# Two steps of VectorE exchanged in the loop that builds the relation table of a GNN layer (one core, fp32)

## The chip, the cores and the metric

One core of a Trainium2 chip runs the whole program. The metric is the time of one execution on the device in microseconds (us). The engines are TensorE (PE in the rows, PEld for its weight loads), VectorE (DVE), ScalarE (ACT), GpSimd (POOL) and SyncE (SP, which only issues transfers). Each works through its own list of instructions in order and waits on semaphores for the others.

## The reference

Two layers over 2500 nodes of 256 features and 42500 edges. Each layer is a graph convolution plus a linear attention, then a mixture of experts. The change lies in the first part of the first one:

```python
xn = _layernorm(x, axis=-1)
W = jnp.einsum('rb,bio->rio', comp, basis)          # 8 relations, 256 x 256 each
H = jnp.einsum('ni,rio->nro', xn, W)                # 2500 x 8 x 256
msg = H[src, etypes]                                # one row of H for each edge
agg = jax.ops.segment_sum(msg, dst, num_segments=2500)
```

The kernel writes H to memory as a table and later gathers one row of it for each edge. So that the sum over `dst` becomes a product with a one-hot matrix, it first gives each edge a slot, sorted by the tile of its destination.

## The kernel before, in words

The nodes are cut into T = 20 tiles of 128. The function `slots_and_front` does two things side by side, tile by tile, for t = 0 to 19; everything else in the program comes after it, behind a barrier of all engines.

The table. `products(t)` on TensorE (line 716) multiplies the turned tile t by the weights of all eight relations: four parts q = 0 to 3 of 512 columns, each into a PSUM bank of its own, 16 matmul records in all. ScalarE copies part q to `h_out[:, q, :, 0]`, rounded to a shorter format (line 655). `low_part(t, q)` on VectorE (line 551) subtracts that copy from the PSUM bank and writes the remainder beside it. SyncE then stores the part (lines 312 and 313). There is one PSUM bank and one part of `h_out` for each q: `products(t + 1)` waits for part q at `h_rest`, which `low_part(t, q)` raises, and ScalarE's copy of tile t + 1 waits until the store of tile t's part q has landed (`h_stored`).

The edges' records. `hots(t, t % 2)` on VectorE (lines 542 to 546) makes the one-hot operands of tile t's edges: three operations of 1536 elements a partition and twelve of 352, into one of two buffers. `records(t)` on TensorE (line 725) multiplies them, 24 matmuls of 352 columns, and adds to two PSUM banks over all tiles. `hots(g)` for g of 2 and more begins with a wait for `hot_used` to reach g - 1, that is, for `records(g - 2)`, which read the same buffer. `records(t)` waits for `hot_ready` of `hots(t)`.

The order in which TensorE takes the work: `products(0)`, and then for each t `products(t + 1)` and `records(t)`. VectorE, before: `low_part(t - 1, 0..3)` and `hots(t)` for each t, and `low_part(19)` at the end. Two small pieces stand between: at t = 3 one operation on `tile_of` (line 593), and at t = 16 the constants of a later stage (`scales`, `mixing_constants`, lines 556 to 581).

Beside this, GpSimd issues 100 indirect scatters of single values (line 382) through its own DMA queue, and then three gathers. The loop's end is `records(19)` with two closing matmuls (line 755), after which VectorE turns the sums into gather indices (lines 599 to 611).

Of the kernel before, what the change touches and what calls it, by code (L numbers as in the profile page):

```python
# [148 lines left out]
def slots_and_front(nc, io, st):  # L149

    with ExitStack() as ctx:
# [262 lines left out]
        def _(dve):  # L414
# [123 lines left out]
            def hots(g, u):  # L538
                if g >= 2:
                    dve.wait_ge(hot_used, g - 1)  # L540
                wide = [EP, P, PW]
                link(dve.tensor_tensor(lo_rec[:, u, 1], st.iota_h[:, :, :], st.slot_lo[:, g:g + 1, :].broadcast_to(wide), ALU.is_equal))
                link(dve.tensor_tensor(lo_rec[:, u, 0], lo_rec[:, u, 1], st.rec_hi[:, g:g + 1, :].broadcast_to(wide), ALU.mult))
                link.inc(dve.tensor_tensor(lo_rec[:, u, 1], lo_rec[:, u, 1], st.rec_lo[:, g:g + 1, :].broadcast_to(wide), ALU.mult))
                for j in range(PC):
                    last = dve.tensor_scalar(hi_hot[:, u, j], column[0:EP, :], st.slot_hi[:, g * CB + j:g * CB + j + 1], None, ALU.is_equal)
                last.then_inc(hot_ready, 1)

            def low_part(t, q):
                dve.wait_ge(h_copied, 4 * t + q + 1)  # L550
                dve.tensor_tensor(h_out[:, q, :, 1].bitcast(F32R), p_h[:, q].rearrange("p (r d) -> p r d", r=2), h_out[:, q, :, 0],  # L551
                                  ALU.subtract).then_inc(h_rest, 1)

            def scales():
                scale = float(DH) ** 0.25
                link.inc(dve.memset(st.cvec[:, 0:H], scale))
                link.inc(dve.memset(st.cvec[:, H:], 1.0))
                link.inc(dve.memset(st.gvec[:, H:], scale))
                link(dve.tensor_scalar(st.gvec[:, 0:H], st.temp[:, :], scale * scale, None, ALU.mult))

            def mixing_constants():
                scale = float(DH) ** 0.25
                turn_b, sel = st.turn_b, st.sel
                link(dve.memset(st.w_f[:, :], 1.0 / N))
                link.inc(dve.memset(st.w_f[P - DH:, CH - 2:CH - 1], 0.5 / N))
                link(dve.memset(st.w_f[0:DH, CH - 1:], scale ** 2 / N))
                link.inc(dve.tensor_copy(st.ident_b[:, :], st.ident[:, :]))
                link.inc(dve.memset(sel[:, :, :], 0.0))
                for k in range(3):
                    part = slice(k * DH, (k + 1) * DH)  # L570
                    for c in range(2):
                        link.inc(dve.tensor_copy(turn_b[part, c * DH:(c + 1) * DH], st.ident[part, part]))
                dve.wait_ge(dv, link.base + link.k)
                ext = turn_b[:, :]
                a = ext.ap
                shifted = bass.AP(ext.tensor, ext.offset + DH // 2 + 1, [a[0], [1, SHIFTS], [1, DH]])
                link.inc(dve.tensor_copy(sel[0:3 * DH, 0].rearrange("p (j e) -> p j e", e=DH),
                                         ext[:, 0:DH].unsqueeze(1).broadcast_to([3 * DH, P // DH, DH])))
                link.inc(dve.tensor_copy(sel[0:3 * DH, 1:CH].rearrange("p c (j e) -> p (c j) e", e=DH), shifted))
                link.inc(dve.tensor_copy(sel[0:3 * DH, CH, DH:DH + DH // 2], ext[:, DH // 2:DH]))  # L580
                link(dve.memset(sel[3 * DH:, CH, 0:DH], 1.0))

            for t in range(T):
                for q in range(4):
                    if t:
                        low_part(t - 1, q)
                hots(t, t % 2)
                if t == SQ_AT + 4:
                    scales()
                    mixing_constants()  # L590
                if t == 3:
                    dve.wait_ge(tiles_found, 1)
                    link(dve.tensor_scalar(st.tile_of[:, 0:NSLOT], p_x[0:1, 1, 0:NSLOT], -1.0, None, ALU.add))
# [2762 lines left out]
```

## Time and profile before

| what | value |
|---|---|
| time, median of 3 runs | 2177.57 us (2175.35 to 2180.71) |
| profiled execution | 2180.71 us, its span 2178.7 us |
| around the span | 2.0 us |
| busy: TensorE, VectorE, ScalarE, GpSimd | 1936.8, 1336.8, 795.2, 991.9 us |
| granted TensorE clock over the span | 0.943 |

A row of the timeline gives the start in us from the span's start, the length, the engine, the line of the kernel, what is written from what, the shapes and the number of instructions in the row; in brackets stands the idle time of the engine before it, and what ended it. Matmuls of one row overlap, so that the step from one row's start to the next says more than the length of a row. A granted clock of 1.00 is 2.4 GHz and 0.50 is 1.2 GHz. The stage of the change lies from 67 to 299 us.

### The profile page before, as it was taken

To read this page: it belongs to the slowest core of one execution; us is meant where nothing else is said; L and a number is where in the kernel's file an instruction comes from. 1 tells how busy PE (TensorE), PEld (TensorE's weight loads), DVE (VectorE), ACT (ScalarE), POOL (GpSimd) and SP (SyncE) were. 2 spreads that over 40 slices of the span, in tenths; PEclk is the share of its full clock that TensorE was granted. 3 is DMA by queue.
4 is the path that set the end of the run, shared out by engine and by line. 5 is a ranking of instruction groups with operands and counts; after the bars stand their busy time and mean duration, and the time that the engine had idled before them with its cause. 6 is when DMAs were issued, how large, how long until landed. Compare 5 with 4: busy or idle time off the path is not lost. (4 is left out here: it accounts for less than half of the span.)

```text
span 2178.7 us, 29767 instructions
## 1 busy us (share of the span) xinstructions
PE 1936.8 (89%) x8938; PEld 1258.0 (58%) x8938; DVE 1336.8 (61%) x2919; ACT 795.2 (37%) x2043; POOL 991.9 (46%) x1029
## 2 busy tenths in 40 slices
PE   4899969788889898499976999999999899999999
PEld 2455645343344446399943767676778656656565
DVE  7777846788788885433255888888897712121211
ACT  3122224243333323144335655555552322333322
POOL 6677327566667660233175777777763300000000
PEclk6799989899999999599978999999999999999999
DMA  4599757566656760722146887778873000000000
GB/s 127 110 190 204 217 218 227 162 172 188 192 166 192 188 191 30 238 70 74 55 143 194 240 253 226 229 229 225 217 224 119 1 0 11 0 10 10 1 10 9
DMA packets 138388, 302.93 MB, mean 139 GB/s; under 512 B 27615, under 2 KB 74342, under 8 KB 138102
## 3 DMA queue, kind: packets, MB, share of 16 engines
q0 software_dynamic: 63792, 197.79, 31.9%
q1 hardware_dynamic: 74438, 103.23, 16.8%
q8 instruction: 74, 1.21, 0.2%
q14 instruction: 84, 0.69, 0.1%
HBM read 239.20 MB, written 61.63 MB: 138 GB/s over the span
## 5 line engine op out<-in xcount | busy, mean ns | idle before, releaser
L908 POOL DMA_INDIRECT rows<-h_table,row_rel x352 | 343.1, 975 | 220.8 <-issue 97.4
L2665 PE MATMUL p_ag<-rows_g,oh_g 128*128 128x260 f32 x1408 | 367.7, 409 | 37.1 <-DVE rows_g L2416 30.3
L2302 POOL DMA_INDIRECT rows_g<-g_table,row_src x352 | 335.1, 952 | 138.3 <-issue 104.2
L2665 PEld LDWEIGHTS p_ag<-rows_g,oh_g 128*128 128x128 f32 x1408 | 253.9, 197 | 118.5 <-issue 65.6
L3032 DVE SCALAR_TENSOR_TENSOR x<-p_yf,cw_f,x 128x256 f32<-128x256 f32 (+1 forms) x160 | 66.4, 477 | 281.4 <-PE p_yf L3192 281.4
L2416 DVE TENSOR_TENSOR rows_g<-rows_g,p_e 128x2048 f32<-128x2048 f32 x88 | 200.3, 2276 | 0.2 <-ACT p_e L2518 0.2
L716 PE MATMUL p_h<-w_rel,xT_f 128*128 128x512 f32 x320 | 147.3, 610 | 16.5 <-DVE h_out L551 13.6
L382 POOL DMA_INDIRECT slot_table<-rec_f,dst_i x100 | 130.9, 1309 | 55.8 <-issue 55.8
L1069 DVE TENSOR_TENSOR fT<-a_sb,p_sel 128x512 f32<-128x512 f32 x200 | 127.6, 680 | 38.2 <-PE p_sel L1343 37.9
L3192 PE MATMUL p_yf<-f,h_f 128*128 128x256 f32 (+1 forms) x640 | 148.5, 386 | 0.8 <-ACT h_f L3084 0.8
L3142 PE MATMUL p_1f<-qT,f 128*128 128x512 f32 (+1 forms) x320 | 142.6, 589 | 0.5 <-ACT qT L3060 0.5
L3084 ACT ACTIVATE h_f<-p_2f,par_b,par_g 128x512 f32<-128x512 f32 (+1 forms) x80 | 61.4, 767 | 221.4 <-PE p_2f L3163 221.4
L3163 PE MATMUL p_2f<-h_f,f 128*128 128x512 f32 (+1 forms) x320 | 140.7, 582 | 0.4 <-DVEq L2979 0.4
L3192 PEld LDWEIGHTS p_yf<-f,h_f 128*128 128x128 f32 (+1 forms) x640 | 119.6, 191 | 24.3 <-issue 6.2
L1291 PEld LDWEIGHTS p_agg<-rows,oh 128*128 128x128 f32 x704 | 93.4, 191 | 52.4 <-issue 44.3
L1291 PE MATMUL p_agg<-rows,oh 128*128 128x256 f32 x704 | 117.1, 306 | 6.5 <-DVE x L985 6.5
L655 ACT CAST h_out<-p_h 128x512 fp32r<-128x512 f32 x80 | 46.9, 587 | 182.9 <-DMA h_table<-h_out 115.3
L1353 PE MATMUL p_y<-fT,kvs 128*64 128x512 f32 x400 | 110.8, 633 | 3.0 <-DVE fT L1069 2.9
L716 PEld LDWEIGHTS p_h<-w_rel,xT_f 128*128 128x128 f32 x320 | 60.6, 195 | 91.5 <-issue 75.6
L2392 DVE TENSOR_TENSOR acc<-acc,p_ag 128x520 f32 x127 | 87.6, 690 | 40.5 <-PE p_ag L2665 39.7
L2497 ACT ACTIVATE away_g<-iota,dloc 128x128 f32<-128x128 f32 x352 | 111.1, 386 | 0.0
L1842 POOL DMA_INDIRECT xg<-xn_table,from_tok x47 | 53.7, 1143 | 124.1 <-PE p_xg L1926 98.6
(513 smaller groups left out, 3531.2 us busy)
## 6 DMA issues: line engine op xcount, KB each, us to landing
h_table<-h_out SPq DMA_DIRECT2D x80, 512.0 KB, 7.1
where_g<-d_table SPq DMA_DIRECT2D x88, 128.0 KB, 4.4
w<-in_L_ffn_W SPq DMA_DIRECT2D x16, 512.0 KB, 9.6
y_table<-yb_g SPq DMA_DIRECT2D x47, 128.0 KB, 1.7
rows<-h_table,row_rel POOLq DMA_INDIRECT x352, 3.7
rows_g<-g_table,row_src POOLq DMA_INDIRECT x352, 4.4
g_table<-row SPq DMA_DIRECT2D x20, 260.0 KB, 2.3
f<-in_L_ffn_W SPq DMA_DIRECT2D x16, 256.0 KB, 6.0
```

What stands on the lines that cost most here:

```text
L382: pool.indirect_dma_start(st.slot_cells, bass.IndirectOffsetOnAxis(ap=dst_i[:, at:at + 1], axis=0), rec_f[:, at:at + 1], None).then_inc(sc ...
L716: last = pe.matmul(p_h[:, q], st.xT_f[:, t % XR, k * P:(k + 1) * P], st.w_rel[:, k, q * 512:(q + 1) * 512], start=k == 0, stop=k == K - 1)
L908: pool.indirect_dma_start(rows[:, r, j].rearrange("p c d -> p (c d)"), None, st.h_rows, bass.IndirectOffsetOnAxis(ap=st.row_rel[:, at:at + ...
L1069: dve.tensor_tensor(fT[:, n % 3, i], a_sb[:, q % 2, i], p_sel[:, i], ALU.mult).then_inc(f_ready, 1)
L1291: last = pe.matmul(p_agg[:, k % 3, at:at + D], oh[:, s % RING, j].bitcast(F32R), rows[:, r, j, c].bitcast(F32R), start=j % w == 0 and c == ...
L2302: pool.indirect_dma_start(rows[:, r, j], None, st.g_table, bass.IndirectOffsetOnAxis(ap=st.row_src[:, at:at + 1], axis=0)).then_inc(gather ...
L2416: dve.tensor_tensor(feats, feats, ex.unsqueeze(3).broadcast_to([P, BATCH, H, HID1]), ALU.mult).then_inc(msg_ready, 1)
L2497: last = nc.scalar.activation(away[:, s % 2, j], st.iota[:, :], ACT.Abs, bias=st.dloc[:, at:at + 1], scale=-1.0)
L2665: last = pe.matmul(p_a[:, k % NS, h, 0:HALF], oh[:, r, j], rows[:, r, j, h * HALF:(h + 1) * HALF], start=j % w == 0, stop=j % w == w - 1)
L3142: last = pe.matmul(p_1[:, s, 0:cols(n)], st.f1[:, e, k, s * P:(s + 1) * P], st.xnT[:, k, at:at + cols(n)], start=k == 0, stop=k == K - 1)
L3163: last = pe.matmul(p_2[:, s, 0:cols(n)], st.f2[:, e, k, s * P:(s + 1) * P], h1[:, n % 2, k, 0:cols(n)], start=k == 0, stop=k == K - 1)
L3192: last = pe.matmul(p_y[0:r, m % 2, j], h2[:, n % 2, s, j * P:j * P + r], st.f3[:, n % NE, s], start=s == 0, stop=s == K - 1)
```

## The change

In the body of VectorE's loop `hots(t)` moves ahead of the four `low_part(t - 1, q)`. No instruction is added or taken away, and no other engine's list changes.

```diff
             for t in range(T):
+                hots(t, t % 2)
                 for q in range(4):
                     if t:
                         low_part(t - 1, q)
-                hots(t, t % 2)
                 if t == SQ_AT + 4:
                     scales()
                     mixing_constants()
```

VectorE at the start of the loop, before: `hots(0)`, `low_part(0)`, `hots(1)`, `low_part(1)`, `hots(2)`. L546 closes a `hots`, L551 is a `low_part`, and the names in brackets are the semaphores that the instruction waits for.

```order
L546 TENSOR_SCALAR wide_hot<-column,slot_hi 125x352 x12
L551 TENSOR_TENSOR h_out<-p_h,h_out 128x2x256 [waits h_copied] x4
L542 TENSOR_TENSOR lo_rec<-iota_h,slot_lo 125x1536
L543 TENSOR_TENSOR lo_rec<-lo_rec,rec_hi 125x1536 [waits dv]
L544 TENSOR_TENSOR lo_rec<-lo_rec,rec_lo 125x1536 [waits dv]
L546 TENSOR_SCALAR wide_hot<-column,slot_hi 125x352 x12
L551 TENSOR_TENSOR h_out<-p_h,h_out 128x2x256 [waits h_copied] x4
L542 TENSOR_TENSOR lo_rec<-iota_h,slot_lo 125x1536 [waits hot_used]
```

The difference at the same place: the four `low_part(0)` no longer stand between `hots(0)` and `hots(1)`.

```order
 L544 TENSOR_TENSOR lo_rec<-lo_rec,rec_lo 125x1536 [waits dv]
 L546 TENSOR_SCALAR wide_hot<-column,slot_hi 125x352 x12
-L551 TENSOR_TENSOR h_out<-p_h,h_out 128x2x256 [waits h_copied] x4
 L542 TENSOR_TENSOR lo_rec<-iota_h,slot_lo 125x1536
 L543 TENSOR_TENSOR lo_rec<-lo_rec,rec_hi 125x1536 [waits dv]
```

From here on each `low_part(t)` stands behind `hots(t + 1)`, where it stood ahead of it. At the end of the loop two of them follow each other:

```order
 L544 TENSOR_TENSOR lo_rec<-lo_rec,rec_lo 125x1536 [waits dv]
 L546 TENSOR_SCALAR wide_hot<-column,slot_hi 125x352 x12
-L551 TENSOR_TENSOR h_out<-p_h,h_out 128x2x256 [waits h_copied] x4
+L551 TENSOR_TENSOR h_out<-p_h,h_out 128x2x256 [waits h_copied] x8
 L599 TENSOR_SCALAR v_f<-p_c 128x352 [waits rec_ready,table_cleared]
 L600 TENSOR_TENSOR v_f<-v_f,p_s 128x352 [waits dv]
```

The last `hots` now stands ahead of `low_part(18)` and `low_part(19)`. TensorE's list is the same before and after. Here is its turn from `records(0)` to `products(2)` and on to `records(1)`:

```order
L725 MATMUL p_s<-wide_hot,lo_rec 128x352
L716 MATMUL p_h<-w_rel,xT_f 128x512 [waits h_rest,xT_in2]
L716 MATMUL p_h<-w_rel,xT_f 128x512
L716 MATMUL p_h<-w_rel,xT_f 128x512 [waits h_rest]
L716 MATMUL p_h<-w_rel,xT_f 128x512
L716 MATMUL p_h<-w_rel,xT_f 128x512 [waits h_rest]
L716 MATMUL p_h<-w_rel,xT_f 128x512
L716 MATMUL p_h<-w_rel,xT_f 128x512 [waits h_rest]
L716 MATMUL p_h<-w_rel,xT_f 128x512
L725 MATMUL p_c<-wide_hot,lo_rec 128x352 [waits hot_ready]
```

`records(t - 1)` is followed at once by `products(t + 1)` and its first wait for `h_rest`; `records(t)` stands behind it. On the mixing constants: they still stand ahead of `hots(17)`, and `low_part(15)` is now ahead of them.

## Rows read from the trace of the kernel before

**Rows 1.** The page: busy time, and busy tenths and clock in 40 slices.

```profile
PE 1936.8 (89%) x8938; PEld 1258.0 (58%) x8938; DVE 1336.8 (61%) x2919; ACT 795.2 (37%) x2043; POOL 991.9 (46%) x1029
PE   4899969788889898499976999999999899999999
PEclk6799989899999999599978999999999999999999
```

**Rows 2.** Windows, TensorE alone: stretch, length, busy (count), clock, DMA share, GB/s.

```profile
94.80:263.80 169.00, 159.66 (x601) 1.00 0.89 198
274.20:284.70 10.50, 10.50 (x42) 1.00 0.52 205
```

**Rows 3.** Waits from 75 to 300 us: engine and line, releaser, total, times, longest.

```profile
ACT h_out L655 <- DMA h_table<-h_out: 115.3, 51, 5.6
DVE h_out L551 <- ACT h_out L655: 36.4, 21, 4.2
PE p_h L716 <- DVE h_out L551: 13.6, 10, 4.3
DVE lo_rec L542 <- PE p_s L725: 10.6, 8, 2.2
```

**Rows 4.** Timeline of VectorE: hots(0) to the start of low_part(2).

```profile
74.95 0.96 DVE L542 TENSOR_TENSOR lo_rec<-iota_h,slot_lo 125x1536 f16<-125x1536 f16 x1
80.91 2.47 DVE L551 TENSOR_TENSOR h_out<-p_h,h_out 128x512 fp32r<-128x512 f32 x4
94.83 0.96 DVE L542 TENSOR_TENSOR lo_rec<-iota_h,slot_lo 125x1536 f16<-125x1536 f16 x1 [2.21 <-PE p_s L725]
100.78 1.87 DVE L551 TENSOR_TENSOR h_out<-p_h,h_out 128x512 fp32r<-128x512 f32 x3
```

**Rows 5.** Timeline of TensorE: products(0), products(1), records(0), products(2), records(1).

```profile
71.24 1.98 PE L716 MATMUL p_h<-w_rel,xT_f 128*128 128x512 f32 x4 [2.37 <-DVEq L504]
73.72 3.70 PE L716 MATMUL p_h<-w_rel,xT_f 128*128 128x512 f32 x8 [0.49 <-DVEq L504]
81.73 9.48 PE L716 MATMUL p_h<-w_rel,xT_f 128*128 128x512 f32 x16 [4.31 <-DVE h_out L551]
91.05 0.31 PE L725 MATMUL p_c<-wide_hot,lo_rec 125*128 125x352 f16 x1
94.63 7.03 PE L716 MATMUL p_h<-w_rel,xT_f 128*128 128x512 f32 x16
101.50 0.32 PE L725 MATMUL p_c<-wide_hot,lo_rec 125*128 125x352 f16 x1
```

**Rows 6.** Windows of one us, TensorE alone, around its first wait.

```profile
77.00:78.00 1.00, 0.42 (x1) 1.00 0.12 2
79.00:80.00 1.00, 0.00 (x0) 0.85 0.12 2
86.00:87.00 1.00, 1.00 (x3) 0.74 1.01 394
592.00:593.00 1.00, 0.55 (x1) 0.50 0.74 197
598.00:599.00 1.00, 1.00 (x5) 0.74 0.17 66
```

**Rows 7.** Timeline of VectorE late in the loop, and GpSimd's scatters by line.

```profile
259.10 0.07 DVE L556 MEMSET cvec<- 128x8 f32 x1
261.67 2.48 DVE L551 TENSOR_TENSOR h_out<-p_h,h_out 128x512 fp32r<-128x512 f32 x4
264.07 0.95 DVE L542 TENSOR_TENSOR lo_rec<-iota_h,slot_lo 125x1536 f16<-125x1536 f16 x1
269.57 2.68 DVE L551 TENSOR_TENSOR h_out<-p_h,h_out 128x512 fp32r<-128x512 f32 x4
L382 POOL DMA_INDIRECT slot_table<-rec_f,dst_i x100: 1182/1236/1884, 67.3 to 236.0; - x100
```

**Rows 8.** Timeline: the last two records, the loop's end, and the last index.

```profile
291.59 0.32 PE L725 MATMUL p_c<-wide_hot,lo_rec 125*128 125x352 f16 x1
295.17 0.31 PE L725 MATMUL p_c<-wide_hot,lo_rec 125*128 125x352 f16 x1
299.32 0.53 DVE L599 TENSOR_SCALAR v_f<-p_c 128x352 f32<-128x352 f32 x1 [6.16 <-PE p_s L755]
```

**Rows 9.** Line 313, the stores of the table: time from issue to landing.

```profile
DMA to landing us min/median/max: 2.6/7.1/14.6
```

## The prediction

> **What bounds the kernel now.** I read the page first: TensorE is busy for 89% of the span, the most of any engine [rows 1]. The slices are 54.5 us long, and the stage of the change (67 to 299 us) lies in the second to the sixth, where TensorE has 8 to 9 tenths (6 in the sixth, which also holds the start of the next stage): it leads here too. Then the windows: from 274.2 to 284.7 us TensorE is busy for all of one round, at the full clock, and over the longer stretch from 94.8 to 263.8 us for 159.66 of 169 us [rows 2]. So a tile costs what TensorE needs for its products and records. The starts of products(1) and (2) and of the records behind them give that round: 94.63 to 101.50 us is 6.87 us for the 16 products, and 91.05 to 94.63 us is 3.58 us for the 24 records [rows 5], together 10.45. Then the waits: ScalarE waits 115.3 us for stores to land, which costs TensorE only the 13.6 us of its own waits for VectorE [rows 3]. VectorE needs 5.95 us for a hots (94.83 to 100.78) and 2.47 for four low parts [rows 4], some 8.4 of 10.45 us, and does it beside TensorE. From the first row of records(0) to that of records(18) 200.54 us pass (91.05 to 291.59) [rows 5, 8], 11.14 a round.
>
> **The change part by part.** Same instructions, same cyclic order on VectorE (low, hots, low, hots), but the hots between low_part(t - 1) and low_part(t) has another number: hots(t + 1) in place of hots(t). Two buffers hold these operands, so it waits for records(t - 1) in place of records(t - 2). TensorE's list is products(t), records(t - 1), products(t + 1), and products(t) itself waits for low_part(t - 1). The added wait therefore closes a ring in which the two engines take turns:
>
> records(t - 1) end, then hots(t + 1), then low_part(t), then products(t + 1), then records(t), then hots(t + 2).
>
> Queued behind the waiting hots are low_part(t), for which TensorE waits at products(t + 1), and SyncE's stores. Its price by rows:
>
> - hots: 5.95 us, from its start to that of the low part [rows 4].
> - From the start of the first low part to the first product: 0.82 us (80.91 to 81.73) [rows 4, 5]. The other three low parts go ahead of TensorE's four parts, at 0.6 us against 1.7 each, and are hidden.
> - products: 6.87 us at the full clock. But TensorE will have stood still for 5.95 + 0.82, some 6.8 us. The row for that is products(1): after a wait of 4.31 us it takes 9.32 us to the first record (81.73 to 91.05) [rows 5]. The reason is in the windows: TensorE worked until 77.4, the clock fell from 2.4 to 1.2 GHz within 79 to 80 us, still in the wait, and came back within 86 to 87 us, 4.8 us after the work had begun [rows 6]. I take 9.32, since the new wait is longer than this one and has nothing in it.
> - records: 3.78 us (91.05 to the start of the released hots at 94.83) [rows 4, 5].
>
> Sum: 5.95 + 0.82 + 9.32 + 3.78 = 19.87 us a round. Once the scatters have been issued (by 236 us), a hots takes 5.50 us (264.07 to 269.57) [rows 7] and a round 19.42.
>
> Start: hots(0) runs 74.95 to 80.9 as before. hots(1) follows and moves low_part(0) to 86.85, products(1) to 87.7 (a wait of 10 us ahead of it, so again slow), records(0) to 97.0, and its release to 100.8 us. It was 94.83 [rows 4].
>
> Rounds: 18, with hots(2) to hots(19). The first seven begin before 236 us: 7 x 19.87 = 139.1. Eleven more: 11 x 19.42 = 213.6. So records(18) ends at 100.8 + 139.1 + 213.6 = 453.5 us. In the trace it ends at 291.59 + 3.78 = 295.4 us [rows 8]. From there on all is as before: records(19) has its operands and follows at once, and low_part(19) and its store are done beside it. Difference: 453.5 - 295.4 = **158.1 us**.
>
> Hidden, and by what: the operation on tile_of and the constants of t = 16 now fall into VectorE's wait for records, which lasts 9.32 + 3.78 less the low parts, some 10 us; the constants need 2.6 us (259.10 to 261.67) [rows 7]. The stores: the copy of part q in the next round must be done one round, 19.87 us, after the low part of the same q; the slowest landing is 14.6 us [rows 9] and a copy takes 0.6, so ScalarE's 115.3 us of waits go. Nothing is gained by that, as they are no longer on the path. The scatters end no later than before, the transfers being spread thinner.
>
> The profiled execution took 2180.7 us, so it would take 2338.8. It is the slowest of the three runs shown, 3.1 us above the median, and against the median the time is 2177.6 + 158.1 = 2335.7. I say 2336 us.
>
> Bounds of the one cost that the trace shows only in few places: the clock's return. Below: it is never lost, and products take 6.87. Above: it came back 4.8 us after work began in the row used, and some 6.1 us after at 592 us (592.45 to 598.5), where the work was sparser [rows 6]. Half of it is the loss: 2.4 and 3.1 us. Over 19 products that is at most 0.6 x 19 = 11 us more, 2348.
>
> **The rivals.**
>
> *The clock does not fall, or only seldom.* Then a round is 5.95 + 0.82 + 6.87 + 3.78 = 17.42 us, and 16.97 after the scatters; start 98.35, eight rounds 139.4 and ten 169.7, end at 407.4, so 112.0 us more: 2290 us. For it: behind a wait of 2.37 us at 71.24 us four records took 1.98 us, the fast pace [rows 5]. Against: the 4.31 us wait [rows 5]. The trace has the fall and the return around one wait [rows 6], and here the loop makes that wait again in each round. The Trainium skill ("TensorE: Matmul & The Clock Gate", section "What's actually happening") says of the clock's ramp that it costs under 1% of a typical kernel's span. By that rule at most some 22 us would come on top of this case, about 2311. The trace so far is on the other side: it has 2.45 us of loss for one wait, and the new order has 19 of them, 46.6 us or 2.1% of the span.
>
> *The clock stays at 1.2 GHz all through.* The products would be twice 6.87 us and the records at most twice 3.58, so 10.5 us on a round of 17.42: 28 us, some 190 us above the case before, near 2480. Against: in the row at 81.73 us the clock came back within the products, and the new bursts are as dense and longer.
>
> *Stores or scatters become the bound.* If landings grew beyond 18 us in the seven scattering rounds, ScalarE's copies would hold the low parts. At 20 us it is 1.5 to 2 us a round, 10 to 14 in all: 2348. Against: half the bytes per us; for: the DMA share is 0.89 even now [rows 2].
>
> *The new wait is as well hidden as the old one.* VectorE waits for records today too, 8 times, 10.6 us in all [rows 3], with no cost to TensorE. Then only the start is late, 6 us: 2184. It would be so if something other than hots released products(t + 1), and nothing does.
>
> *Faster: the operands made a tile ahead take VectorE out of TensorE's way.* In the 18 rounds TensorE lost 200.5 - 18 x 10.45 = 12.4 us. If VectorE, once free of hots, met each copy the moment it is made, these would go, less 6 us at the start: 2177.6 - 12.4 + 6.0 = 2171 us. This decides if records(t - 1) is done when low_part(t - 1) is. Against: TensorE has the whole products(t) in between, which cannot start before that low part.
>
> **How the numbers follow.** The forecast 0.82, no fall of the clock 0.06, clock low throughout 0.02, DMA as bound 0.05, hidden wait 0.02, faster 0.03. A time within 0.3% (6.5 us, about what a measurement of this kernel tells from no change) is the hidden wait alone. Slower: 0.95, the same 0.02, faster 0.03. The range reaches from just below the case without a fall of the clock, 2287, to 2358, which is the upper bound of the clock (2348) with some 10 us of late stores on it.
>
> **What would show it.** In the new trace: (1) TensorE idle some 6.8 us ahead of nearly each product from the second on, released by the low part (line 551), and in the view of waits 18 of them, about 122 us in all, and one of 10 us. (2) VectorE's first operation of hots (line 542) waiting for records (line 725) about 10 us, 18 times. (3) The clock below 1.00 in each round, and products of about 9.3 us. (4) ScalarE's wait for stores almost gone. (5) The loop's end (line 599) near 457 us in place of 299.32 [rows 8], and everything behind it shifted by that and unchanged. I am wrong if the round is not near 19.9 us, by the clock if it is 17.4, or if hots(t + 1) starts right behind the low part.

## The result, and the profile after

| what | before | after |
|---|---|---|
| median | 2177.64 us (2175.35 to 2180.71, 4 runs) | 2336.69 us (2332.98 to 2340.45, 4 runs) |
| ratio to before, 95% interval | | 1.073 (1.0702 to 1.0756) |
| profiled span, granted TensorE clock | 2178.7 us, 0.943 | 2336.1 us, 0.914 |

The kernel became 159 us slower. The busy times of the page hardly say where: TensorE has 45.6 us more of it, the others none. The slices do. The stage of the change now fills the second to the eighth slice (of 58.4 us each), and in all of them TensorE has 6 tenths, with a clock of 7, and 8 in the last (the page of the kernel after; the rows of before are in [rows 1]).

```profile
PE 1982.4 (85%) x8938; PEld 1271.4 (54%) x8938; DVE 1333.4 (57%) x2919; ACT 794.8 (34%) x2043; POOL 986.4 (42%) x1029
PE   5666666687888898977997789999998989999999
PEclk6777777888999999987997989999999989999999
```

The waits from 75 to 470 us of the kernel after, as in [rows 3]: engine and line, releaser, total, times, longest.

```profile
DVE lo_rec L542 <- PE p_s L725: 204.7, 18, 12.0
PE p_h L716 <- DVE h_out L551: 126.8, 19, 9.3
ACT h_out L655 <- DMA h_table<-h_out: 17.9, 2, 15.0
DVE h_out L551 <- ACT h_out L655: 7.0, 4, 2.8
```

The first two are the two halves of the ring. VectorE's hots wait for TensorE's records 18 times, once for each of hots(2) to hots(19), where they waited 10.6 us in all. TensorE's products wait for the low part 19 times. The two waits that filled the list before, for stores and for copies, are nearly gone, and nothing was gained by it.

VectorE's timeline of the kernel after shows two full rounds; it answers to [rows 4].

```profile
80.80 0.94 DVE L542 TENSOR_TENSOR lo_rec<-iota_h,slot_lo 125x1536 f16<-125x1536 f16 x1
86.81 2.46 DVE L551 TENSOR_TENSOR h_out<-p_h,h_out 128x512 fp32r<-128x512 f32 x4
100.88 0.96 DVE L542 TENSOR_TENSOR lo_rec<-iota_h,slot_lo 125x1536 f16<-125x1536 f16 x1 [11.61 <-PE p_s L725]
106.90 2.46 DVE L551 TENSOR_TENSOR h_out<-p_h,h_out 128x512 fp32r<-128x512 f32 x4
121.16 0.96 DVE L542 TENSOR_TENSOR lo_rec<-iota_h,slot_lo 125x1536 f16<-125x1536 f16 x1 [11.80 <-PE p_s L725]
435.50 0.96 DVE L542 TENSOR_TENSOR lo_rec<-iota_h,slot_lo 125x1536 f16<-125x1536 f16 x1 [11.49 <-PE p_s L725]
459.42 0.53 DVE L599 TENSOR_SCALAR v_f<-p_c 128x352 f32<-128x352 f32 x1 [6.16 <-PE p_s L755]
```

From the release of hots(2) at 100.88 to that of hots(19) at 435.50 us there are 17 rounds: 19.68 us each. The loop ends at 459.42, where it ended at 299.32 us [rows 8], 160.1 us later. Behind it the profiled execution of the kernel after has 1876.7 us and that of the one before 1879.4 us: nothing there became slower.

TensorE's timeline of the kernel after, for [rows 5]:

```profile
107.72 9.82 PE L716 MATMUL p_h<-w_rel,xT_f 128*128 128x512 f32 x16 [6.88 <-DVE h_out L551]
117.38 0.32 PE L725 MATMUL p_c<-wide_hot,lo_rec 125*128 125x352 f16 x1
127.96 9.94 PE L716 MATMUL p_h<-w_rel,xT_f 128*128 128x512 f32 x16 [6.60 <-DVE h_out L551]
137.74 0.32 PE L725 MATMUL p_c<-wide_hot,lo_rec 125*128 125x352 f16 x1
```

And windows of one us of TensorE alone, for [rows 6]: stretch, length, busy (count), clock, DMA share, GB/s.

```profile
102.00:103.00 1.00, 0.00 (x0) 0.98 0.12 2
103.00:104.00 1.00, 0.00 (x0) 0.50 0.00 0
107.00:108.00 1.00, 0.28 (x1) 0.50 0.12 2
113.00:114.00 1.00, 1.00 (x4) 0.90 1.02 328
```

TensorE stops at about 100.8. The clock is down to 1.2 GHz from 103 us on and back at 2.4 GHz only in the window from 113 us, some 5.5 us after the products began (0.90 is the mean of that window, so that the step falls near 113.2). From 107.72 to 117.38 they take 9.66 us where the undisturbed ones took 6.87.

### The profile page after: what moved, and what is told of

It is laid out like the page before. It is cut to its first block and busy times, and to the rows that moved or that the text cites. A ratio compares the mean times of both kernels' runs of the same rounds, so it can differ in the third digit from the quotient of the medians.

```text
span 2336.1 us, 29767 instructions
## 1 busy us (share of the span) xinstructions
PE 1982.4 (85%) x8938; PEld 1271.4 (54%) x8938; DVE 1333.4 (57%) x2919; ACT 794.8 (34%) x2043; POOL 986.4 (42%) x1029
## 5 line engine op out<-in xcount | busy, mean ns | idle before, releaser
L716 PE MATMUL p_h<-w_rel,xT_f 128*128 128x512 f32 x320 | 192.8, 769 | 129.2 <-DVE h_out L551 126.8
L716 PEld LDWEIGHTS p_h<-w_rel,xT_f 128*128 128x128 f32 x320 | 78.1, 252 | 234.2 <-issue 228.8
L382 POOL DMA_INDIRECT slot_table<-rec_f,dst_i x100 | 126.0, 1260 | 47.0 <-issue 47.0
L542 DVE TENSOR_TENSOR lo_rec<-iota_h,slot_lo 125x1536 f16<-125x1536 f16 x20 | 19.2, 958 | 204.9 <-PE p_s L725 204.7
```

The source lines that it names most:

```text
L382: pool.indirect_dma_start(st.slot_cells, bass.IndirectOffsetOnAxis(ap=dst_i[:, at:at + 1], axis=0), rec_f[:, at:at + 1], None).then_inc(sc ...
L716: last = pe.matmul(p_h[:, q], st.xT_f[:, t % XR, k * P:(k + 1) * P], st.w_rel[:, k, q * 512:(q + 1) * 512], start=k == 0, stop=k == K - 1)
```

## The experiments

The kernel before was timed again beside each group on its chip: 2186.05 us with the first four, 2171.3 with the next four, 2168.63 with two more and 2167.2 with the last two. So the ratios are what to compare, and for large differences the loop's end in each profile too (the start of the first operation on `v_f`, 299.32 us before and 459.42 after). For small ones that end is no measure: e7_qk, which takes the same time as the kernel before, ends its loop at 287.34 us in its profile.

The theory is the ring of the prediction: the wait of hots(t + 1) for records(t - 1) makes VectorE and TensorE take turns, and the turns cost the clock. The main rival is that the low parts simply stand behind a longer piece of work on VectorE, so that TensorE gets them late whatever the buffers are.

**A third buffer** (e1_three), on the order after the change. The sizes of the buffers and the index in `records` follow suit and are not shown:

```diff
-                if g >= 2:
-                    dve.wait_ge(hot_used, g - 1)
+                if g >= 3:
+                    dve.wait_ge(hot_used, g - 2)
...
-                hots(t, t % 2)
+                hots(t, t % 3)
...
-        h_out = sb("h_out", [P, HQ, R // HQ, 2, D])
+        h_out = st.qk[:, 0:2 * R * D].rearrange("p (q r c d) -> p q r c d", q=HQ, r=R // HQ, c=2)
```

> The order after the change, with three buffers for the one-hot operands in place of two (hots(g) waits for records(g - 3)); to make room, h_out lies in memory that is unused in this stage. Theory (the new wait of hots(t + 1) for records(t - 1) closes a ring of VectorE and TensorE): the wait is gone, a round is back at 10.5 to 11.1 us, only the start is 6 us late: 2171 to 2184 us. Rival (low parts behind a hots delay TensorE whatever the buffers are): rounds stay near 19.7 us and the time near 2335 us.

Measured: 2188.82 us, a ratio of 1.0017 (0.9994 to 1.004), the loop's end at 307.98 us. The time lies above the 2171 to 2184 us expected, but so does the kernel before beside it, 2186.05 us; the ratio lies within what was expected. The whole loss is gone but for some us, with the order of the change left as it is. Of the waits of this kernel from 75 to 300 us the one on the records is down from 204.7 to 5.2 us:

```profile
DVE lo_rec L542 <- PE p_s L725: 5.2, 3, 2.2
```

The rival falls: a low part behind a hots costs by itself at most some 9 us (the upper end of the interval), of which some 6 were expected at the start. What costs is what the hots waits for.

**One buffer, old order** (e3_one), on the kernel before (`records` reads buffer 0 too):

```diff
-                if g >= 2:
-                    dve.wait_ge(hot_used, g - 1)
+                if g >= 1:
+                    dve.wait_ge(hot_used, g)
...
-                hots(t, t % 2)
+                hots(t, 0)
```

> The order before the change, with one buffer for the one-hot operands: hots(t) waits for records(t - 1). Theory (the new order makes the second buffer useless, since the ring is that of one buffer): the same rounds as after the change, 2333 to 2340 us. Rival (the order of low part and hots costs by itself): the old order stays fast, 2178 to 2200 us.

Measured: 2341.91 us, a ratio of 1.0721 (1.0676 to 1.0765), the loop's end at 463.26 us. The old order with one buffer has the same loss as the new order with two. Its waits from 75 to 470 us show the same pair:

```profile
DVE lo_rec L542 <- PE p_s L725: 218.5, 19, 12.0
PE p_h L716 <- DVE h_out L551: 124.2, 19, 9.0
```

So the change took the second buffer out of use without touching it. The loop's end is 3.8 us later than that of the kernel after: in this order the constants of t = 16 stand between a hots and the low part behind it, and TensorE's wait there is 8.99 us.

**The clock by itself** (e2_fill), on the kernel after: 40 matmuls on constants fill TensorE's waits ahead of 16 of the products.

```diff
+FILL = 40
...
+                if 2 <= t < T - 2:
+                    for _ in range(FILL):
+                        pe.matmul(p_x[:, 0, 0:NSLOT], before[0:EP, :], st.iota_s[0:EP, :], start=True, stop=True)
```

> The order after the change, and 40 matmuls of 352 columns on constants behind each of records(2) to records(17), into a PSUM bank that is free then: some 6 us of extra work of TensorE, inside its wait of 6.4 to 6.8 us. Theory (the ring's products are slow because the clock falls in each wait): the clock stays at 2.4 GHz, 16 of the products take 6.9 us in place of some 9.4, and the time is 16 x 2.5 = 40 us shorter, 2297 us. Rival (the products are slow for another reason, or the extra work gets in their way): 2336 us or more.

Measured: 2298.52 us, 1.5 us from the 2297 expected, a ratio of 1.0524 (1.048 to 1.0567), the loop's end at 419.27 us, 40.15 us earlier than that of the kernel after. Two of the rounds in TensorE's timeline:

```profile
146.72 7.10 PE L717 MATMUL p_h<-w_rel,xT_f 128*128 128x512 f32 x16 [0.93 <-DVE h_out L552]
164.22 7.11 PE L717 MATMUL p_h<-w_rel,xT_f 128*128 128x512 f32 x16 [0.85 <-DVE h_out L552]
```

The round is 17.50 us, the products last 7.1 (a row's length; they were 9.82 and 9.94), and the windows of this kernel have the full clock throughout the stretch:

```profile
146.00:236.00 90.00, 85.40 (x405) 1.00 0.47 133
236.00:400.00 164.00, 160.23 (x770) 1.00 0.35 132
```

More work made the kernel some 40 us faster, which splits the loss. The 16 products concerned gave back 40 us. In the kernel after, all 19 products that follow a wait take 178.9 us to their first records, 48.4 us more than 19 x 6.87, and 2.45 of these were lost before the change too. So some 46 of the 160 us are the clock, and the other 114 the engines' turns. For a better kernel it is no way, since without the ring there is nothing to fill.

**One operation of hots done twice**, after the change (e4_dup_after) and before it (e5_dup_before):

```diff
-                link(dve.tensor_tensor(lo_rec[:, u, 1], st.iota_h[:, :, :], st.slot_lo[:, g:g + 1, :].broadcast_to(wide), ALU.is_equal))
+                for _ in range(2):
+                    link(dve.tensor_tensor(lo_rec[:, u, 1], st.iota_h[:, :, :], st.slot_lo[:, g:g + 1, :].broadcast_to(wide), ALU.is_equal))
```

> The order after the change, with the first operation of every hots (line 542, 0.98 us from its start to the next one's) done twice. Theory (every hots lies on the ring): 20 x 0.98 = 19.6 us longer than the kernel after, 2356 us where the kernel before takes 2177.6. Rival (TensorE or the stores bound the rounds after the change, and VectorE has time to spare): 2336 to 2338 us.

> The order before the change, with the same operation done twice. Theory (before the change hots runs beside TensorE, except hots(0), for which products(1) wait): 1 us longer, 2179 us. Rival (VectorE is on the path before the change too): up to 19.6 us longer, 2197 us.

Measured after the change: 2352.14 us, 1.0835 (1.0804 to 1.0865), the loop's end at 475.80, 16.4 us later; 19.6 were expected. By the ratios it is some 23 us, with intervals that leave 10 to 35 open: the times do not tell 16.4 from 19.6, and the shortfall is a reading of two profiles. Before the change: 2174.99 us, 1.0037 (1.0016 to 1.0058), that is 3.5 to 12.6 us where 1 was expected and the rival had 19.6. After the change the hots is on the path. Before it, it is mostly hidden, but not as wholly as my 8.4 of 10.45 us a round made it. With two operations VectorE has 9.4 of 10.45, and from 75 to 300 us it waited 20.5 us for copies where it had waited 36.4 [rows 3]. Why TensorE loses some 8 us by it was not settled: in this kernel's profile the loop ends at 295.97 us, within what one execution differs from another, and its ten times spread over 18 us (2170.62 to 2188.36), so that a part of the 8 us may be chance.

**Stores** (e10_after_deep on the kernel after, e6_deep on the one before): `h_out` gets a second buffer, in memory that this stage leaves unused, and the copies wait for the store two tiles back.

```diff
-        h_out = sb("h_out", [P, HQ, R // HQ, 2, D])
+        h_out = st.qk[:, 0:4 * R * D].rearrange("p (u q r c d) -> p u q r c d", u=2, q=HQ, r=R // HQ, c=2)
...
-                    if t:
-                        act.wait_ge(h_stored[q], 16 * t)
+                    if t >= 2:
+                        act.wait_ge(h_stored[t % 2][q], 16 * (t // 2))
```

> The order after the change, with two buffers for h_out. Theory (on the ring a copy has a whole round's time, and no store is waited for): the time of the kernel after, a ratio of 1.073, within 3 us. Rival (stores that land late lengthen the ring in the rounds with scatters): 10 us or more shorter, a ratio of 1.068 or less.

> The order before the change, with two buffers for h_out, in memory that is unused in this stage: ScalarE's copies wait for the store two tiles back. Theory (before the change the only loss of TensorE in this stage, 12.4 us over 18 rounds, comes from copies that wait for stores): rounds of 10.45 us, 2165 us. Rival (in the rounds with scatters the transfers themselves are the bound, DMA share 0.98 there): a gain of at most 4 us, 2174 to 2178 us.

After the change: 2335.46 us, a ratio of 1.0763 (1.0744 to 1.0782), against 2336.69 us with one buffer. The ratio is higher than 1.073 because the kernel before was faster on this chip (2168.63 us); the loop ends at 459.29 us, where it ended at 459.42. No sign of the 10 us that late stores would have given back, and the ring's waits are the same 204.4 and 126.9 us. Before the change: 2174.12 us, a ratio of 0.9947 (0.9925 to 0.9969), which looked like the 12 us of the theory. The two runs that follow put it in doubt.

**The same with the place alone** (e7_qk): only the line with `h_out` from e1_three, on the kernel before.

> The order before the change, with one buffer for h_out as before, only moved to the memory that e1_three, e6_deep and e9_late_deep use. A control: theory (the place does not matter): within 0.2% of the kernel before. Rival (the place matters, and the gain of e6_deep and e9_late_deep comes from it): 5 us or more off the kernel before.

Measured: 2167.67 us, a ratio of 0.9996 (0.9985 to 1.0007). On this chip the place by itself changes nothing (e6_deep ran on another one, where it was not tried). What bears on the theory is its profile. With one buffer, as before, TensorE is busy for all of the window from 94 to 280 us, where it had 176.66 us of work in the profile of the kernel before. (The row: busy time and count of TensorE, its weight loads, VectorE, ScalarE and GpSimd, then clock, DMA share, GB/s.)

```profile
94.00:280.00 186.00, 186.00 (x706) 113.06 (x704) 151.06 (x361) 41.85 (x72) 113.69 (x87) 1.00 0.83 213
```

So an execution with one buffer can run without the 12 us that TensorE loses in the profiled execution of the kernel before. That the kernel before, with `h_out` in its own place, does so as well is argued from the equal times on this chip; no profile of it shows it.

**Stores once more** (e11_deep_again: e6_deep unchanged, on another chip).

> e6_deep once more, on another chip. The profile of e7_qk, with one buffer, has TensorE busy for all of 94 to 280 us, so that the 12 us lost in the profiled execution of the kernel before are not lost in every execution. Theory (the second buffer spares the executions in which stores land late, and these are common): a ratio of 0.994 to 0.997 again. Rival (the gain of e6_deep was one of a slow chip): 0.998 to 1.001.

Measured: 2165.67 us, a ratio of 0.9998 (0.9986 to 1.0009) over 12 runs. The gain did not come back, and the rival of this run holds. On the chip of e6_deep the kernel before took 2186 us, on this one 2167. So a second buffer helped on one chip and not on the other; a third one, with e9_late_deep, comes below. What decides it, no run here tells.

**The other way round** (e8_late), on the kernel before: hots later by one low part, not earlier.

```diff
             for t in range(T):
+                if t == T - 1:
+                    hots(t, t % 2)
                 for q in range(4):
-                    if t:
-                        low_part(t - 1, q)
-                hots(t, t % 2)
+                    low_part(t, q)
+                if t < T - 1:
+                    hots(t, t % 2)
...
-            for q in range(4):
-                low_part(T - 1, q)
```

> The order before the change moved the other way: low_part(t) ahead of hots(t), for the last tile hots(19) first. Theory (TensorE takes what it waits for first, low_part(0), and its 4.31 us wait and the slow products(1) behind it go; hots(t) has the time of records(t - 1) and products(t + 1)): records(0) start 5.8 us earlier, 2172 us. Rival (hots(t), now behind the last copy of tile t, comes too late for records(t) in some rounds, or the rounds with scatters are bound by transfers and take the gain back): 2175 to 2182 us.

Measured: 2166.93 us, a ratio of 0.9978 (0.9963 to 0.9992), by which it is 4.8 us faster (1.7 to 8.0). TensorE's timeline of this kernel shows products(1) run on from products(0), without the wait of 4.31 us and at the fast pace:

```profile
73.67 10.57 PE L716 MATMUL p_h<-w_rel,xT_f 128*128 128x512 f32 x24 [0.49 <-DVEq L504]
88.43 7.03 PE L716 MATMUL p_h<-w_rel,xT_f 128*128 128x512 f32 x16
```

Its waits from 75 to 300 us show the other side, which the rival named: records now wait for hots in a few rounds, where a late copy holds up the low part ahead of it.

```profile
PEld p_c L725 <- DVE wide_hot L546: 14.7, 7, 4.1
PE p_c L725 <- DVE wide_hot L546: 9.5, 6, 3.3
```

**Both** (e9_late_deep, and the same kernel again as e12_both_again): the edits of e8_late and e6_deep.

> Both edits: the order of e8_late and the two buffers for h_out of e6_deep. Theory (the two losses are different ones, the start's and the copies'): gains add up, 5.8 + 11.9 = 18 us below the kernel before, a ratio of 0.992. Rival (with an earlier start the rounds of the scatters are bound by transfers): no better than e6_deep, a ratio of 0.995.

> e9_late_deep once more, on the same chip as e11_deep_again. Theory (the gains of the order and of the second buffer add up): a ratio of 0.992 to 0.994, some 5 us below e11_deep_again. Rival: the same as e11_deep_again.

Measured: 2155.96 us, a ratio of 0.9927 (0.9906 to 0.9949), and again 2159.45 us, 0.9963 (0.995 to 0.9976). The first is what the theory expected (0.992); the second missed its 0.992 to 0.994, as it missed the rival. This is the best kernel of all, 5 to 20 us below the one before over both intervals. In the second pair it is 6.2 us below e11_deep_again on the same chip, the order alone, as in e8_late (4.8 us): two comparisons for the order. The second buffer (with `h_out` moved, as in e7_qk) is all the difference between e8_late and e9_late_deep, on one chip: 11.0 us (2166.93 and 2155.96), and in their profiles the loop ends at 292.91 and 283.08 us. With e6_deep it has thus gained on two chips, and with e11_deep_again nothing on a third. The kernel before took 2186.05, 2171.3 and 2167.2 us on them.

## Why the prediction was right, point by point

**The ring.** Right, and the cause of it shown from both sides: a third buffer opens it (1.0017), one buffer in the old order closes it (1.0721). The forecast was 2336 us, the median 2336.69. That they agree to 0.7 us is luck: in the profiles the loop took 2.0 us more than forecast and what follows it 2.7 us less.

**The terms.** From the rows of after: hots 6.02 us (100.88 to 106.90) for 5.95; low part to product 0.82 (106.90 to 107.72), as forecast; products 9.66 and 9.78 (127.96 to 137.74) for 9.32; records 3.78 (117.38 to 121.16), as forecast. The start was forecast at 100.8 and came at 100.88. The mean round of 17 was 19.68 us; the forecast had seven of 19.87 and ten of 19.42, a mean of 19.60. The loop's end came 160.1 us later for 158.1.

**The mis-sized term.** The products were put at one value for all rounds. While the scatters ran they took 9.5 to 9.9 us, up to 0.6 more than forecast. Later they took 8.4 to 9.9 in turn. These partly cancelled: over all 19 the sum is 178.9 us for 177.1. The term rested on one wait, behind which the clock came back after 4.8 us; in the new loop it came back after 2.9 to 6.0 us (three rows of it in the last section). VectorE's wait for the records was put at about 10 us and is 11.4 (204.7 / 18). The terms give 0.82 + 9.32 + 3.78 - 2.47 = 11.45; I had taken them together too roughly. That number carried nothing.

**The clock.** As forecast it fell in each wait, and its rival (2290 us) did not come. The Trainium skill ("TensorE: Matmul & The Clock Gate", section "What's actually happening") puts the clock's ramp at under 1% of a typical kernel's span. Here the run with the filled waits gave back 40 us, 1.7% of 2336, and the measurement decides. The same page (section "HAM oscillation — how this bites in real kernels") describes a loop in which every wait, there one for a DMA, slows the clock, so that its return is paid for again in each round. The trace agrees: the clock is 0.50 in the window from 107 us, where the products begin, and the last section has its return in three more rounds.

**Stores, scatters, constants.** Hidden, as forecast. The copies' wait for stores fell from 115.3 to 17.9 us, the stores with a second buffer changed nothing on the ring, and GpSimd issued its last scatter at 222.2 us (236.0 before).

**The hidden wait, the clock low throughout, and faster.** None came. The last named 12.4 us that TensorE loses in the rounds before the change. That was read from one execution, and the profile of e7_qk shows one without that loss. The forecast rests on it more than it says: the 158.1 us are counted from the end of an old loop that holds these 12.4 us. Where the kernel before took 2168.63 us, the ring with a second `h_out` (e10_after_deep, 2335.46) was 167 us slower, for the ring's time hardly moved. The forecast met the number because the kernel before that it was measured against took 2177.6 us.

**What VectorE could spare before the change.** "Does it beside TensorE" was too simple a reading of 8.4 in 10.45 us: one operation more, 1 us a round, cost 3.5 to 12.6 us. It did not enter the sum, since the change adds no work.

## What to carry to other kernels

An operation may be moved ahead of another only as far as the buffers behind it allow. Ask for the moved producer which consumer it now waits for, and whether that consumer stands behind something that only the same engine can release; if so, the two engines take turns and a double buffer works as a single one. The price is then the sum of the pieces around the ring and not the longest engine's share, and each piece is to be taken from a row that stands behind a wait of the same length, because TensorE is slower there. One such row is little: behind equal waits the same products took 8.4 to 9.9 us here.

## What the runs showed of the hardware that I had not expected

The products behind equal waits do not take equal time. After the change, rounds with scatters soon settled at 20.4 us with products of 9.8 to 9.9. Without scatters three lengths followed each other, as in these rows of TensorE's timeline of the kernel after (the products to the first record take 8.40, 9.38, 9.86 and 8.41 us; the rounds are 18.52, 19.50 and 19.99 us):

```profile
229.72 8.56 PE L716 MATMUL p_h<-w_rel,xT_f 128*128 128x512 f32 x16 [6.44 <-DVE h_out L551]
248.24 9.54 PE L716 MATMUL p_h<-w_rel,xT_f 128*128 128x512 f32 x16 [6.38 <-DVE h_out L551]
267.74 10.03 PE L716 MATMUL p_h<-w_rel,xT_f 128*128 128x512 f32 x16 [6.38 <-DVE h_out L551]
287.73 8.57 PE L716 MATMUL p_h<-w_rel,xT_f 128*128 128x512 f32 x16 [6.38 <-DVE h_out L551]
```

The rest of each round is the same 10.1 us, so that the products alone make the difference, and the clock makes theirs. Three windows of one us, of TensorE alone, hold its return in the first three of these rounds (0.67, 0.93 and 0.69 are means; all windows from the start of the products to there have 0.50):

```profile
232.00:233.00 1.00, 1.00 (x3) 0.67 0.95 361
253.00:254.00 1.00, 1.00 (x3) 0.93 1.08 393
273.00:274.00 1.00, 1.00 (x3) 0.69 0.94 277
```

By these means the clock came back at about 232.7, 253.1 and 273.6 us, that is 2.9, 4.9 and 5.9 us after the products began. Half of it on top of 6.87 us is 8.3, 9.3 and 9.8 us, which is what they took to within 0.1 us.

With one operation more in each hots (e4_dup_after) the rounds with scatters were 20.5 us all the same: the wait was a microsecond longer and the products behind it 0.9 us shorter.

```profile
152.32 9.11 PE L717 MATMUL p_h<-w_rel,xT_f 128*128 128x512 f32 x16 [7.89 <-DVE h_out L552]
172.84 9.10 PE L717 MATMUL p_h<-w_rel,xT_f 128*128 128x512 f32 x16 [7.81 <-DVE h_out L552]
```

Once the scatters were done, the three lengths did not come back: its rounds stayed at 20.2 to 20.6 us (products of 9.1 to 9.4), 1.1 us longer than the mean of 19.3 after the change. So the 3.2 us by which its 16.4 fell short of 19.6 were saved in the rounds with scatters. On a ring that crosses the clock's fall, a microsecond of another engine's work need not come out as one of time.
